# Expert blocks ordered by rank over all experts, with one quad of the shared network placed behind the block loop

**Trace summary.** One profiled execution on the slowest core, in us unless ns is written; L12 is line 12 of the kernel. 1 busy time (PEld: TensorE's weight loads), 2 busy tenths in 40 slices (PEclk: granted clock), 3 DMA queues, 4 the chain that ended last, 5 costly groups with the idle time before them and its releaser, 6 DMA issues.

```text
span 149.8 us, 4141 instructions
## 1 busy us (share of the span) xinstructions
PE 131.7 (88%) x1085; PEld 117.9 (79%) x1086; DVE 86.9 (58%) x397; ACT 54.4 (36%) x101; POOL 81.7 (55%) x107
## 2 busy tenths in 40 slices
PE   5999999395899999799999999999999999999200
PEld 5786999241879375699999999999999999999100
DVE  6349699898888501545555555454555555535542
ACT  3135838792932442233333333333333333330000
POOL 5640505177777777777377777555545545556000
PEclk9999999999999999999999999999999999999965
DMA  4999999011113424233112222212222222129295
GB/s 154 265 400 351 301 418 398 18 36 54 61 56 113 129 74 108 54 90 94 55 37 72 85 76 72 74 52 71 71 56 71 71 71 70 53 69 278 68 318 199
DMA packets 16877, 19.35 MB, mean 129 GB/s; under 512 B 2515, under 2 KB 13782, under 8 KB 16608
## 3 DMA queue, kind: packets, MB, share of 16 engines
q1 hardware_dynamic: 14592, 14.93, 31.8%
q0 software_dynamic: 2272, 4.27, 8.6%
HBM read 12.86 MB, written 6.78 MB: 131 GB/s over the span
## 4 chain that ended last, share of the span: by engine, by line
PE 75%; DVE 13%; DMA 5%; issue 2%; SPq 1%; POOL 1%; ACT 0%; POOLq 0%; DVEq 0%
PE bank L693 23%; PE wide_ps L705 23%; PE wide_ps L638 7%; PE bank L625 6%; DVE x L884 3%; PE bank L499 3%; PE bank L687 3%; DMA acts_sb<-picked 3%; PE bank L485 2%; DVE stat L853 2%; DMA picked<-y_sb,goes_to 2%; PE bank L549 1%; PE wide_ps L513 1%; PE bank L532 1%; DVE acc L968 1%
## 5 line engine op out<-in xcount | busy, mean ns | idle before, releaser
L825 ACT ACTIVATE hT<-bank 128x512 f32<-128x512 f32 x39 | 23.3, 597 | 51.0 <-PE bank L693 51.0
L693 PE MATMUL bank<-xgT,w_blk 128*128 128x128 f32 x312 | 41.3, 275 | 0.1
L705 PE MATMUL wide_ps<-w_sb,hT 128*128 x312 | 41.2, 275 | 0.0
L446 POOL DMA_INDIRECT routed<-sent,place x32 | 31.8, 995 | 12.5 <-issue 8.2
L693 PEld LDWEIGHTS bank<-xgT,w_blk 128*128 128x128 f32 x312 | 37.9, 192 | 0.3 <-DVE goes_to L1055 0.3
L705 PEld LDWEIGHTS wide_ps<-w_sb,hT 128*128 128x128 f32 x312 | 38.0, 192 | 0.1
L474 POOL DMA_INDIRECT picked<-y_sb,goes_to x24 | 23.7, 987 | 21.2 <-DVE y_sb L1065 20.9
L1065 DVE TENSOR_SCALAR y_sb<-wide_ps,row_gate 128x128 f32<-128x128 f32 x24 | 8.4, 351 | 21.7 <-PE wide_ps L705 21.7
L468 POOL DMA_INDIRECT picked<-y_early,goes_to x15 | 15.0, 1002 | 5.1 <-issue 4.0
L1052 DVE COPY w_blk<-w_sb 128x512 f32 x39 | 16.6, 426 | 0.0
L625 PE MATMUL bank<-x2nT,w_sb 128*128 128x512 f32 x32 | 15.1, 605 | 0.8 <-ACT x2nT L771 0.8
(11 more groups left out here) (149 smaller groups left out, 147.0 us busy)
## 6 DMA issues: line engine op xcount, KB each, us to landing
w_sb<-w_cols SPq DMA_DIRECT2D x2, 2048.0 KB, 14.6
xg<-routed SPq DMA_DIRECT2D x39, 66.0 KB
acts_sb<-acts SPq DMA_DIRECT2D x4, 512.0 KB, 6.5
acts_sb<-picked SPq DMA_DIRECT2D x8, 256.0 KB, 3.9
acts_sb<-acts SPq DMA_DIRECT2D x4, 256.0 KB, 7.0
out_rows<-acc SPq DMA_DIRECT2D x4, 256.0 KB, 2.4
routed<-empty_row SPq DMA_DIRECT2D x15, 66.0 KB
w_sb<-w_cols SPq DMA_DIRECT2D x2, 256.0 KB, 8.0
```

Of the source, the lines that this page charges most:

```text
L446: G.indirect_dma_start(routed, bass.IndirectOffsetOnAxis(place[:, i, k:k + 1].bitcast(U32), 0), sent[:, i, k, :], None).then_inc(sent_high ...
L693: last = mm(ps_hT[u][:, c * P:(c + 1) * P], w1_blk[:, u, c * P:(c + 1) * P], xgT[:, u, :], start=True, stop=True)
L705: last = mm(ps_yb[u][:, 0:D], hT[:, u, c * P:(c + 1) * P], w2_sb[:, bass.ds(e, 1), c, :].rearrange("p a d -> p (a d)"), start=(c == 0), st ...
L825: A(hT[:, u, :], ps_hT[u][:], ACT.Silu).then_inc(hT_done, 1)
```

**Starting point.**

| | us |
|---|---|
| median of three runs | 152.98 (151.97 to 154.04) |
| the profiled execution's own time | 151.7 |
| its span in the trace | 149.8 |
| TensorE (PE) busy | 131.7 (88%) |
| TensorE weight loads (PEld) busy | 117.9 (79%) |
| VectorE (DVE) busy | 86.9 (58%) |
| GpSimd (POOL) busy | 81.7 (55%) |
| ScalarE (ACT) busy | 54.4 (36%) |

**Reference program.**

```python
def reference(x, ctx_1024, w_q, w_k, w_v, shared_w1, shared_w2, experts_w1, experts_w2, gate_w):
    # x, ctx_1024: (32, 64, 128) f32; 2048 tokens of width 128
    x = x + cross_attention(layernorm(x), ctx_1024, ctx_1024, w_q, w_k, w_v, causal)
    n = layernorm(x).reshape(2048, 128)
    shared = silu(n @ shared_w1.T) @ shared_w2.T           # hidden width 512
    top_k_gates, top_k_idx = top_k(n @ gate_w.T, 2)        # 2 of 8 experts
    gates = scatter(softmax(top_k_gates), top_k_idx)
    h = einsum('td,ehd->teh', n, experts_w1)               # 8 experts, hidden width 512
    expert_out = einsum('teh,edh->ted', silu(h), experts_w2)
    return x + (shared + einsum('ted,te->td', expert_out, gates)).reshape(x.shape)
```

**Modification.**

- The blocks stand rank by rank: the first 128 rows of each of the 8 experts, then the second 128 of each, and so on. Blocks without rows come last.
- The tables (row, expert and rows needed of each block) are made for 128 candidates (16 ranks of 8 experts), one on each partition. Two small TensorE products number the valid candidates and put their values in order. Three flags per candidate say which block is the last to hold rows of the tiles up to 7, up to 11 and up to 15.
- The scatters to `routed` go in three parts, tiles 0 to 5, 6 to 10 and 11 to 15, both rows of each tile in the same part; a block waits for as many parts as its rows need.
- The rows of `picked` are ordered so that one partition's tiles are contiguous. Reading back goes in three pieces (quads 0 and 1, quad 2, quad 3), each behind the last block that holds rows of it.
- The shared network takes its quads in the order 0, 1, 3, 2. All of quad 2, both layers, runs on TensorE behind the loop; of quad 3 half of the second layer runs between the first transposes of the loop and the first block.
- Every block's result has a buffer of its own; fills of empty rows are issued by two engines.

The declarations of buffers and semaphores and a few constants are left out below.

```diff
--- before.py
+++ after.py
@@ -35,11 +35,11 @@
 TAKEN = -3.0e38
 RSQRT_MAGIC = float(0x5F3759DF)
 THIRDS = ((0, 3), (3, 6), (6, 8))
-HIGH_AHEAD = 3
+PARTS = ((0, 6), (6, 11), (11, 16))
+SHARED = (0, 1, 3, 2)
 ROW = 132
 NOWHERE = 1 << 20
-EARLY = 12
-PEELED = 5
+EARLY = 15
 U = 3
 
 
...
@@ -296,12 +303,21 @@
                 body((TURNS - 1) * U + u, TURNS - 1, u)
 
 
+        BACK = ((0, 2), (2, 3), (3, 4))
+        results = picked.rearrange("(k p i) d -> k p i d", k=2, i=TILES)
+
+        def fill_tails(eng, k):
+
+            eng.wait_ge(tails_known, 1)
+            for e in range(k, NE, 2):
+                r = eng.value_load(tail_row[0:1, e:e + 1], min_val=P, max_val=P + NE * REGION - P)
+                eng.dma_start(routed[bass.ds(r, P), :], empty_row[:]).then_inc(tails_done[k], 16)
+
         block = ctx.enter_context(nc.Block())
 
         @block.sync
         def _(sp):
             sp.dma_start(w_sb[:, 0:W_EARLY], w_small[:, 0:W_EARLY]).then_inc(ld_w, 16)
-            tiles = [slice(q * QT, (q + 1) * QT) for q in range(QUADS)]
             for g in range(GROUPS):
                 quads = range(g * QG, (g + 1) * QG)
                 for q in quads:
@@ -314,27 +330,24 @@
             sp.dma_start(w2_sb[:, NE, :, :], w2_cols[:, NE, :, :]).then_inc(ld_shared, 16)
 
             sp.wait_ge(route_consts, 1)
-            for k in range(SPARE):
-                r = k * P
-                sp.dma_start(routed[r:r + P, :], empty_row[:]).then_inc(tails_done, 16)
+            sp.dma_start(routed[0:P, :], empty_row[:]).then_inc(spare_done, 16)
             sp.dma_start(w1_sb[:, 0:NE, :], w1_cols[:, 0:NE, :]).then_inc(ld_experts, 16)
             sp.dma_start(w2_sb[:, 0:NE, :, :], w2_cols[:, 0:NE, :, :]).then_inc(ld_experts, 16)
 
-            sp.wait_ge(tails_known, 1)
-            for e in range(NE):
-                r = sp.value_load(tail_row[0:1, e:e + 1], min_val=0, max_val=SPARE * P + NE * REGION - P)
-                sp.dma_start(routed[bass.ds(r, P), :], empty_row[:]).then_inc(tails_done, 16)
+            fill_tails(sp, 0)
             sp.wait_ge(blocks_known, 1)
 
             def look_up(b):
 
-                r = sp.value_load(block_row[0:1, bass.ds(b, 1)], min_val=0, max_val=SPARE * P + NE * REGION - P)
+                r = sp.value_load(block_row[0:1, bass.ds(b, 1)], min_val=0, max_val=NE * REGION)
                 if isinstance(b, int) and b < EARLY:
-                    return r, sp.value_load(rows_needed[0:1, b:b + 1], min_val=1, max_val=3)
+                    return r, sp.value_load(rows_needed[0:1, b:b + 1], min_val=1, max_val=len(PARTS))
                 return r, None
 
             ahead = [look_up(b) for b in range(2)]
-            sp.wait_ge(tails_done, 16 * (SPARE + NE))
+            sp.wait_ge(spare_done, 16)
+            for k in range(2):
+                sp.wait_ge(tails_done[k], 16 * (NE // 2))
 
             def load_block(b, turn, u):
                 first = isinstance(turn, int) and turn == 0
@@ -343,33 +356,28 @@
 
                     sp.wait_ge(rows_ready, needed)
                 elif isinstance(b, int) and b == EARLY:
-                    sp.wait_ge(rows_ready, 3)
+                    sp.wait_ge(rows_ready, len(PARTS))
                 if not first:
                     sp.wait_ge(w1_ready, b - U + 1)
                 sp.dma_start(xg[:, u, :], routed[bass.ds(r, P), :]).then_inc(ld_blk[u], 16)
 
             all_turns(sp, load_block, peeled=EARLY // U + 1)
 
-
-            sp.wait_ge(early_sent, 16 * PEELED * U)
-            landed = [sp.value_load(low_landed[0:1, u:u + 1], min_val=16, max_val=16 * (TURNS - PEELED))
-                      for u in range(U)]
+            for j, (q0, q1) in enumerate(BACK):
+                counts = [sp.value_load(landed[0:1, j * U + u:j * U + u + 1], min_val=16, max_val=16 * TURNS)
+                          for u in range(U)]
+                for u in range(U):
+                    sp.wait_ge(yb_sent[u], counts[u])
+                for k in range(2):
+                    sp.dma_start(acts_sb[:, q0:q1, 2 * k, :],
+                                 results[k, :, q0 * QT:q1 * QT, :].rearrange("p (q i) d -> p q (i d)", i=QT)
+                                 ).then_inc(ld_y[k][j], 16)
+            for n, (q0, q1) in ((2, (0, 2)), (3, (3, 4)), (4, (2, 3))):
+                sp.wait_ge(high_added, n)
+                sp.dma_start(out_rows[:, q0 * QT:q1 * QT, :], acc[:, q0 * QT:q1 * QT, :]).then_inc(stored, 16)
+            sp.wait_ge(stored, 16 * 3)
             for u in range(U):
-                sp.wait_ge(yb_sent[u], landed[u])
-            for q in range(QUADS):
-                sp.dma_start(y_quad(0, q),
-                             picked[q * QW:(q + 1) * QW, :].rearrange("(i p) d -> p i d", p=P)).then_inc(ld_y[0][q], 16)
-
-            for u in range(U):
-                sp.wait_ge(yb_sent[u], 16 * (TURNS - PEELED))
-            for q in range(QUADS):
-                sp.dma_start(y_quad(1, q),
-                             picked[T + q * QW:T + (q + 1) * QW, :].rearrange("(i p) d -> p i d", p=P)
-                             ).then_inc(ld_y[1][q], 16)
-            for q in range(QUADS):
-                sp.wait_ge(high_added, q + 1)
-                sp.dma_start(out_rows[:, tiles[q], :], acc[:, tiles[q], :]).then_inc(stored, 16)
-            sp.wait_ge(stored, 16 * QUADS)
+                sp.wait_ge(yb_sent[u], 16 * TURNS)
 
         @block.gpsimd
         def _(pool):
...
-                   channel_multiplier=1).then_inc(route_consts, 1)
-
-            G.memset(mark_only[:], 0.0).then_inc(rows_ready, 1)
-            pool.wait_ge(rows_ready, 1)
+            G.iota(sent[:, :, :, D].bitcast(I32), pattern=[[1, TILES], [T, 2]], base=0,
...
@@ -444,34 +452,28 @@
                 else:
                     pool.wait_ge(x2n_done, i + 1)
                 G.indirect_dma_start(routed, bass.IndirectOffsetOnAxis(place[:, i, k:k + 1].bitcast(U32), 0),
-                                     sent[:, i, k, :], None).then_inc(sent_high if k else sent_low, 16)
-
-            for i in range(GT):
-                send(i, 0)
-            for i in range(HIGH_AHEAD):
-                send(i, 1)
-            for i in range(GT, TILES):
-                send(i, 0)
-            for i in range(HIGH_AHEAD, TILES):
-                send(i, 1)
-                if i == 2 * HIGH_AHEAD - 1:
-                    pool.wait_ge(sent_low, 16 * TILES)
-                    G.memset(mark_only[:], 0.0).then_inc(rows_ready, 1)
-                    pool.wait_ge(rows_ready, 2)
-
-            pool.wait_ge(sent_high, 16 * TILES)
-            G.memset(mark_only[:], 0.0).then_inc(rows_ready, 1)
-            pool.wait_ge(rows_ready, 3)
-
-            for b in range(PEELED * U):
+                                     sent[:, i, k, :], None).then_inc(sent_part[m], 16)
+
+            def mark_part(m):
+                i0, i1 = PARTS[m]
+                pool.wait_ge(sent_part[m], 32 * (i1 - i0))
+                G.memset(mark_only[:], 0.0).then_inc(rows_ready, 1)
+                pool.wait_ge(rows_ready, m + 1)
+
+            for m, (i0, i1) in enumerate(PARTS):
+                for k in range(2):
+                    for i in range(i0, i1):
+                        send(m, i, k)
+                        if m and k == 0 and i == i0 + 1:
+                            mark_part(m - 1)
+            mark_part(len(PARTS) - 1)
+
+            for b in range(BLOCKS):
+                turn, u = divmod(b, U)
                 pool.wait_ge(yb_ready, b + 1)
-                G.indirect_dma_start(picked, bass.IndirectOffsetOnAxis(goes_to[:, b:b + 1], 0), y_early[:, b, :], None,
-                                     bounds_check=2 * T - 1, oob_is_err=False).then_inc(early_sent, 16)
-
-            for b in range(PEELED * U, BLOCKS):
-                u = b % U
-                pool.wait_ge(yb_ready, b + 1)
-                G.indirect_dma_start(picked, bass.IndirectOffsetOnAxis(goes_to[:, b:b + 1], 0), y_sb[:, u, :], None,
+                if turn:
+                    pool.wait_ge(yb_sent[u], 16 * turn)
+                G.indirect_dma_start(picked, bass.IndirectOffsetOnAxis(goes_to[:, b:b + 1], 0), y_sb[:, b, :], None,
                                      bounds_check=2 * T - 1, oob_is_err=False).then_inc(yb_sent[u], 16)
 
         @block.tensor
@@ -606,38 +608,52 @@
             def count():
 
                 pe.wait_ge(o_read, GROUPS)
-
-                for t in range(TILES):
-                    last = mm(ps_count[:, 0:NE], ones_b[:], chosen[:, t, :], start=(t == 0), stop=(t == TILES - 1))
-                last.then_inc(count_psum, 1)
-
-            def up(q, c0, c1):
-
-                if q == 0 and c0 == 0:
+                mm(ps_count[:, 0:TILES * NE], ones_b[:], chosen[:], start=True, stop=True).then_inc(count_psum, 1)
+
+            def number_slots():
+
+                pe.wait_ge(valid_known, 1)
+                mm(ps_count[:, P:P + 1], before[:], valid_b[:], start=True, stop=True).then_inc(slot_psum, 1)
+
```

(246 more changed lines are left out.)

24 lines of the change are left out of this document (13 added, 11 removed).

**Effect.** Faster: a run takes 3.0% less time than it did.

| | before | after |
|---|---|---|
| median of four runs, us | 153.01 (151.97 to 154.04) | 148.59 (148.22 to 150.86) |
| ratio, with its 95% interval | | 0.9703 (0.962 to 0.9787) |
| the profiled execution's own time, us | 151.7 | 148.22 |
| its span, us | 149.8 | 146.5 |
| TensorE busy, us | 131.7 | 134.6 |

What follows compares the result with a forecast made beforehand. TensorE bounds the kernel from the shared network to the last block; loop start near 56.9 us, 74.0 us of loop to 130.9 and the work behind it give a span of 142.5 us, or 145.8 us measured, range 143.2 to 150.5.

Steps and rivals of the forecast that it cites:

- three terms: Start of the loop near 56.9 us, the loop's 74.0 us for 39 blocks, and the stretch behind it to 142.5 us.
- the shorter end: Behind the loop: moved first layer, activation, second layer, addition and store run from 130.9 to 142.5 us, hiding the read-back.
- The loop kept its length: In the loop: 39 blocks keep their 74.0 us and end near 130.9 us.
- The rival: In the loop: an early block waits for the third part until about 76 us; time near 160 us; slower given 0.06.
- the start of the loop: Ahead of the loop: about 5.6 us leaves, 0.9 us is given back, so it begins near 56.9 us, not 61.63.
- new stops: Ahead of the loop: stops at the tables and the activation, given back as 0.9 us.

**Why the prediction was right, and which step of it was mis-sized.**

The prediction was 145.8 us with a range of 143.2 to 150.5; the kernel took 148.59 us, 0.9703 (0.962 to 0.9787) of the time before. Direction and range held. Of its three terms, two came out and one did not.

**The main cause of the gain is the shorter end.** In the kernel before, the second half of the read-back was issued 4.7 us after the last block's product, and VectorE added the last results 11.4 us after it; TensorE had 3.7 us of work there and then nothing. After the change the blocks without rows come last and the read-back of the last quad waits only for blocks that hold rows, so it is issued before the loop ends; TensorE fills the time with a whole shared quad. The stretch behind the loop fell from 14.2 to 11.4 us, 2.8 of the 3.3 us by which the span got shorter; the prediction said 11.6. That the early read-back carries this is shown by the run in which the last read-back waited for all 39 blocks: the stretch was 13.5 us again. (Its time, 0.9818 of that before, cannot be told from 0.9703 by the intervals, as its loop happened to start 1.26 us earlier.) That the quad's first layer is worth moving is shown by the run with it put back ahead of the loop, 151.32 us: the layer cost 4.4 us there and 2.2 us behind the loop, so the move gains about 2 us, and the clock made up the rest of the difference.

**The loop kept its length.** The prediction said 74.0 us for 39 blocks; it took 74.1. The rival, a block of the first ranks that waits for late rows, did not come: the three parts in which rows are scattered to the experts' regions were marked as landed at 47.9, 60.9 and 73.4 us, and TensorE idled nowhere in the loop.

**The step that was mis-sized is the start of the loop.** The prediction took 5.6 us of work and waits off the stretch ahead of it and gave back 0.9 us for new stops, which put the start at 56.9 us instead of 61.63. It started at 61.00: 5.0 us were given back. It also had the first rows loaded near 48 us, when they have landed; the first load was issued at 54.50 us, behind the fills of empty rows. Two causes carry nearly all of the loss, and the runs part them:

- ScalarE issued half of the fills of empty rows behind each expert's last row, each with an address loaded from a table. No activation ran for 7.15 us, and TensorE, which needed one, waited 2.3 us. The prediction put this part of the diff at nothing. With all fills made ahead of the counts the wait was gone and the kernel took 144.37 us, with a clock that stayed full in that trace too; the fills' share of the earlier start is about 2 us. Giving all eight fills to SyncE did not help: the first load then waited for the fills, TensorE waited 4.8 us for that load, and the kernel took 151.45 us. By the Trainium skill, DMA: Bandwidth & Descriptors, Issuing engines are not separate DMA queues, several issuing engines save only the time in which a sequencer initiates a DMA, "which is usually small relative to the DMA itself". The traces agree that this time is what is saved, but here it is not small: eight fills occupied SyncE for 8.4 us, about 1.0 us each, while a fill in that run landed a median 2.0 us after its issue.
- In the profiled execution the granted clock of TensorE was at half from 28.8 to 35.6 us, after waits that the trace of the kernel before has too, there at full clock. Four product instructions took 3.75 us where the same four took 1.96 us before. Before, TensorE then waited 2.15 us for VectorE's logits; after, moved work fills that wait, so the delay passes on to the ranks, the counts and the loop. In the run with extra products in the waits the clock stayed full, the loop started at 59.35 us, and two of four executions took 145.70 and 146.38 us. So this half clock cost about 1.7 to 2.3 us; the prediction had no term for it.

With the fills ahead and, in that trace, the clock full throughout, the loop started at 57.16 us and the span was 142.8 us, where the prediction's sum had 56.9 and 142.5. So its other terms were right in size. What stays open is why the clock fell. It stayed full after the same waits in the trace of the kernel before and, without extra products, in that with the fills ahead; it was at half for 3.4 us in three traces of other runs that share this part of the code, and for 6.8 us in that of the kernel after. So the extra products are not shown to have kept it up, and a part of the 5.0 us, which are read from one trace, was the chance of that execution. Nor does the clock alone set the time: one execution of the kernel after had a mean granted clock of 0.988 and took 148.55 us, the profiled one 0.977 and 148.22 us. No trace of the kernel before shows the half clock in this stretch, so how much of it that kernel would have absorbed was not measured.

**What to carry to other kernels.**

Work moved from ahead of a loop to behind it pays only where the stretch behind it is waiting for something else, as here, where a layer cost 4.4 us ahead and 2.2 us behind: find first what ends that wait, here the read-back of results, and release it by the last block that matters. A DMA with an address from a table costs its issuing engine time, here about 1 us each on SyncE, so look at what that engine owes the others at that moment. And before a stretch is counted as shorter by the work taken out, look for slack there that had been hiding something.

**What the runs showed of the hardware.**

- ScalarE's first fill of empty rows, the first DMA of its queue in the kernel, held its sequencer for 2.25 us in the trace after; the three behind it took 0.34 to 0.36 us each. In the three other runs in which ScalarE issued these fills, the first took 2.40 to 2.56 us. Each fill also needed a load of its address, of about 0.3 to 0.5 us, and steps around it, so four of them took from 46.2 to 53.0 us.
- The same row of waits of TensorE, 26 to 29.4 us, was followed by half clock in the trace after, for 6.8 us, and by full clock in those before and with the fills ahead; in three runs that share this part of the code the half clock lasted 3.4 us. By the Trainium skill, TensorE: Matmul & The Clock Gate, What's actually happening, the lower rate is the default and TensorE's own activity releases the higher one; the trace agrees in that the clock rose again at 35.6 us under steady products. No run here shows what decides between the two outcomes.
